# Output projection from a block-diagonal y, and one semaphore for each step's h

### What is the reference?

```python
def _L0_cond_ref(x, conv_w, conv_b, Wp, bp, Ws, bs, A_log, dt_log, Wo, bo):
    ...
    def step(state, inputs):
        u_t, b_t, c_t = inputs
        state = decay * state + dt * b_t * u_t
        return (state, c_t * state)
    ...
    y = jnp.swapaxes(ys, 0, 1)
    return y @ Wo + bo

def _L1_cond_ref(x, h0, Wx, Wh, b):
    xW = jnp.einsum('ntd,dh->nth', x, Wx) + b
    def step(h_prev, xw_t):
        h_next = jnp.tanh(h_prev @ Wh + xw_t)
        return (h_next, h_next)
    _, hs = jax.lax.scan(step, h0, jnp.swapaxes(xW, 0, 1))
    return jnp.swapaxes(hs, 0, 1)

x = x + _L0_cond_ref(x, cond_1024[:, None, :], ...)
x = x + _L1_cond_ref(x, cond_1024, ...)
```

### Which lines change?

The two zero-padded copies of Wo become one tile with Wo stacked twice, and the zeros move to y: y gets two blocks along its free dimension, and each half j of the partitions is written to its own block. The output matmuls then take 256 columns each and are half as many. `scan_out` becomes two instructions over 64 partitions each. Besides, the two semaphores that counted h over the whole run become 32, one for each half m and step s, which count the blocks.

```diff
-        Wo_sb = sb("Wo_sb", [P, 2, D])
+        Wo_sb = sb("Wo_sb", [P, D])
...
-        y = sb("y", [P, STEPS, BH])
+        y = sb("y", [P, 2, STEPS, BH])
...
-        h_ready = [sem(f"h_ready{m}") for m in range(2)]
+        h_ready = [[sem(f"h_ready{m}_{s}") for s in range(STEPS)] for m in range(2)]
...
+        def wait_h(engine, m, n, s):
+            engine.wait_ge(h_ready[m][s], n + 1 + (s == STEPS - 1))
...
-                    pool.wait_ge(h_ready[m], 1 + 8 * (i + 1))
+                    wait_h(pool, m, i // 2, part * 8 + 7)
...
-                nc.scalar.activation(h[:, m, s, :].rearrange("p (j b) -> p j b", j=2), src, ACT.Tanh).then_inc(h_ready[m], 1)
+                nc.scalar.activation(h[:, m, s, :].rearrange("p (j b) -> p j b", j=2), src, ACT.Tanh).then_inc(h_ready[m][s], 1)
...
-                to = x1_ps.rearrange("p (m j n) -> p m j n", m=2, j=2)
-                for j in range(2):
-                    for c in range(P // w):
-                        at = m * P + c * w
-                        last = nc.tensor.matmul(to[c * w:(c + 1) * w, m, j, :], Wo_sb[:, j, at:at + w],
-                                                y[:, :, :].rearrange("p t b -> p (t b)"),
-                                                start=True, stop=True, skip_group_check=True)
+                for c in range(P // w):
+                    at = m * P + c * w
+                    last = nc.tensor.matmul(x1_ps[c * w:(c + 1) * w, m * COLS:(m + 1) * COLS], Wo_sb[:, at:at + w],
+                                            y[:, :, :, :].rearrange("p j t b -> p (j t b)"),
+                                            start=True, stop=True, skip_group_check=True)
...
             with pe.Fori(0, BLOCKS) as n:
+                turn = n + 1
                 for s in range(STEPS):
-                    pe.wait_ge(h_ready[0], n * 16 + (s + 1))
+                    pe.wait_ge(h_ready[0][(s - 1) % STEPS], turn)
                     step(s, 0, 0)
-                    pe.wait_ge(h_ready[1], n * 16 + (s + 1))
+                    pe.wait_ge(h_ready[1][(s - 1) % STEPS], turn)
...
-            nc.vector.memset(Wo_sb[N:P, 0, :], 0.0).then_inc(Wo_zeroed, 1)
-            nc.vector.memset(Wo_sb[0:N, 1, :], 0.0).then_inc(Wo_zeroed, 1)
+            nc.vector.memset(y[N:P, 0, :, :], 0.0).then_inc(y_zeroed, 1)
+            nc.vector.memset(y[0:N, 1, :, :], 0.0).then_inc(y_zeroed, 1)
...
-                nc.vector.scalar_tensor_tensor(out=y[:, :, :].rearrange("p t b -> p b t"),
-                                               in0=z_tanh[:, :].rearrange("p (b t) -> p b t", b=BH),
-                                               scalar=logs_sp[:, 1:2], in1=state[:, :, 1:],
-                                               op0=ALU.mult, op1=ALU.mult).then_inc(y_ready, 16)
+                for j in range(2):
+                    half = slice(j * N, (j + 1) * N)
+                    nc.vector.scalar_tensor_tensor(out=y[half, j, :, :].rearrange("p t b -> p b t"),
+                                                   in0=z_tanh[half, :].rearrange("p (b t) -> p b t", b=BH),
+                                                   scalar=logs_sp[half, 1:2], in1=state[half, :, 1:],
+                                                   op0=ALU.mult, op1=ALU.mult).then_inc(y_ready, 8)
```

More of the change, by code:

```diff
@@ L122, in build @@
         shifts_ready = sem("shifts_ready")
-        Wo_zeroed = sem("Wo_zeroed")
+        y_zeroed = sem("y_zeroed")
         diag_ready = sem("diag_ready")
@@ L312, in _ @@
             for j in range(2):
-                act.dma_start(Wo_sb[j * N:(j + 1) * N, j, :], Wo).then_inc(Wo_in, 16)
+                act.dma_start(Wo_sb[j * N:(j + 1) * N, :], Wo).then_inc(Wo_in, 16)
             def evacuate(k):
@@ L352, in _ @@
                 nc.scalar.activation(h[:, k, STEPS - 1, :], params[:, V_TAPS + k * TAPS:V_TAPS + (k + 1) * TAPS],
-                                     ACT.Copy).then_inc(h_ready[k], 1)
+                                     ACT.Copy).then_inc(h_ready[k][STEPS - 1], 1)
             act.wait_ge(logs_act, 1)
@@ L521, in _ @@
             pe.wait_ge(Wo_in, 32)
-            pe.wait_ge(Wo_zeroed, 2)
+            pe.wait_ge(y_zeroed, 2)
             pe.wait_ge(bp_ready, 1)
@@ L610, in prefill @@
                     if n:
-                        dve.wait_ge(h_ready[m], STEPS * n + 1)
+                        wait_h(dve, m, n - 1, STEPS - 1)
                     else:
@@ L770, in add_last_half @@
                     for m in range(2):
-                        dve.wait_ge(h_ready[m], 1 + 8 * i + until)
+                        wait_h(dve, m, BLOCKS - 1, 7 + until)
                         ins = nc.vector.tensor_tensor(
```

### What did one profiled run look like?

The page is one execution under the profiler, slowest core; times in us unless marked ns, Lnnn a source line. Parts: engine busy times, 40 slices in busy tenths (PEclk is TensorE's granted clock), DMA queues, the critical chain, the costliest instruction groups (busy, mean ns, idle before and its releaser), DMA issues.

```text
span 214.8 us, 24624 instructions
## 1 busy us (share of the span) xinstructions
PE 201.0 (94%) x11272; PEld 168.7 (79%) x11272; DVE 164.7 (77%) x481; ACT 131.9 (61%) x684; POOL 34.7 (16%) x91
## 2 busy tenths in 40 slices
PE   7899766999999999999999999999999999999995
PEld 6667555787888879797979787888879797979784
DVE  1777977689899898999898989899998999243201
ACT  2352632767666676767585767676676767585442
POOL 2000020121212111111212121212111111212110
PEclk9999988999999999999999999999999999999999
DMA  5998124665544836292727563564536012000000
GB/s 186 367 392 345 30 83 127 224 235 205 183 136 158 283 84 246 67 342 71 268 75 271 170 238 105 189 226 150 193 97 240 31 30 69 24 24 26 26 24 24
DMA packets 15157, 33.63 MB, mean 157 GB/s; under 512 B 1440, under 2 KB 10400, under 8 KB 13600
## 3 DMA queue, kind: packets, MB, share of 16 engines
q1 hardware_dynamic: 14544, 32.51, 44.5%
q10 hardware_dynamic: 592, 0.89, 1.2%
HBM read 29.20 MB, written 4.19 MB: 155 GB/s over the span
## 4 chain that ended last, share of the span: by engine, by line
PE 82%; DVE 2%; issue 2%; ACT 1%; DVEq 0%
PE psum L478 38%; PE psum L469 14%; PE psum L429 12%; PE psum L459 7%; PE psum L438 7%; PE psum L448 4%; ACT h L382 1%; DVE conv_acc L728 1%; DVE y L681 0%; DVE state L673 0%; DVE conv L728 0%; DVE state L660 0%; DVE out_sb L772 0%; DVE z_log L644 0%; DVE z_log L651 0%
## 5 line engine op out<-in xcount | busy, mean ns | idle before, releaser
L478 PEld LDWEIGHTS psum<-h,Wxh_sb 128*32 128x32 f32 x8192 | 115.4, 110 | 35.6 <-ACT h L382 30.5
L478 PE MATMUL psum<-h,Wxh_sb 128*32 128x16 f32 x8192 | 124.5, 186 | 8.0 <-ACT h L382 2.6
L382 ACT ACTIVATE h<-psum 128x16 f32<-128x16 f32 x512 | 88.0, 184 | 67.7 <-PE psum L478 57.2
L728 DVE SCALAR_TENSOR_TENSOR conv_acc<-x_sb,params,conv_acc 128x256 f32<-128x256 f32 x168 | 76.4, 507 | 0.2
L469 PE MATMUL psum<-x,Wxh_sb 128*32 128x128 f32 (+1 forms) x1032 | 48.2, 275 | 0.0
L285 POOL TENSOR_TENSOR out_sb<-x,h 128x128 f32<-128x128 f32 x62 | 30.3, 510 | 88.9 <-ACT h L382 88.9
L429 PE MATMUL psum<-slots,diag 128*32 128x256 f32 x512 | 40.2, 381 | 0.0
L696 DVE SCALAR_TENSOR_TENSOR x<-psum,params,x_sb 128x128 f32<-128x128 f32 x64 | 19.4, 345 | 13.7 <-PE psum L478 9.8
L335 ACT ACTIVATE z_sq<-z_exp,shifts 128x128 f32<-128x128 f32 x64 | 24.8, 393 | 0.1
L469 PEld LDWEIGHTS psum<-x,Wxh_sb 128*32 128x32 f32 (+1 forms) x1032 | 24.6, 111 | 0.2 <-issue 0.2
L459 PE MATMUL psum<-y,Wo_sb 128*32 128x128 f32 (+1 forms) x520 | 22.4, 282 | 0.4 <-DVE y L681 0.4
(11 more groups left out here) (53 smaller groups left out, 100.5 us busy)
## 6 DMA issues: line engine op xcount, KB each, us to landing
slots<-in_x SPq DMA_DIRECT2D x12, 1280.0 KB, 5.7
out_dram<-out_sb SPq DMA_DIRECT2D x32, 128.0 KB, 1.7
x_sb<-in_xp SPq DMA_DIRECT2D x7, 512.0 KB, 6.8
x_now<-in_xb SPq DMA_DIRECT2D x14, 256.0 KB, 2.6
early<-in_x_first SPq DMA_DIRECT2D x3, 512.0 KB, 8.8
third<-in_x SPq DMA_DIRECT2D x2, 640.0 KB, 11.9
slots<-in_x SPq DMA_DIRECT2D x4, 320.0 KB, 3.1
early<-in_x_first ACTq DMA_DIRECT2D x1, 512.0 KB, 5.4
```

The costliest lines, as they stand in the source:

```text
L382: nc.scalar.activation(h[:, m, s, :].rearrange("p (j b) -> p j b", j=2), src, ACT.Tanh).then_inc(h_ready[m], 1)
L478: last = nc.tensor.matmul(to[q * Q:(q + 1) * Q], Wh_sb[:, k, at:at + Q], before, start=False, stop=k == 1, skip_group_check=True)
L728: ins = nc.vector.scalar_tensor_tensor(out=(conv if last else conv_acc)[:, k, :, :], in0=x_sb[:, k, :, first:first + JCOLS], scalar=params ...
```

### What were the times without the change?

| What | Value |
|---|---|
| time, median of 3 runs | 217.83 us (216.97 to 218.66) |
| the profiled execution: its time | 216.66 us |
| the profiled execution: span | 214.8 us |
| TensorE matmul, busy in the span | 201.0 us (94%) |
| VectorE, busy in the span | 164.7 us (77%) |
| VectorE, busy in 92 to 104 us of the span | 11.05 of 12.00 us |
| TensorE, busy in 92 to 104 us | 11.76 of 12.00 us |
| TensorE's waits for the tanh, 55 to 200 us | 2.1 us in total, 12 times, longest 0.2 us |
| recurrence matmuls (L478), output matmuls (L459) | 8192 records, mean 186 ns; 520 records, mean 282 ns |
| y on VectorE (L681), 55 to 200 us | 13 times, mean 460 ns |

### Did it help?

The kernel now needs 1.2% more time.

The kernel after took 219.67 us, median of 4 runs (219.27 to 219.84); the kernel before, in the runs beside it, 217.4 us (216.04 to 218.66). The ratio is 1.0117, with a 95% interval from 1.0077 to 1.0158: slower by 2.3 us. The ratios in this document are estimated from fast executions alone and are not the quotient of the two medians (1.0104 here). The profiled execution of after took 219.27 us with a span of 217.5 us, against 216.66 and 214.8 us before.

The account below looks back on a forecast made before the run. The prediction took TensorE to set the pace inside the loop, at 0.72 us for a step with full background work. Its sum was 217.8 + 0.5 (y at the start) - 0.3 (cheaper issue, slack) = 218.0 us, range 215.6 to 219.3.

Parts of the forecast that it names:

- In the middle of the run that is hidden: VectorE, mid-run: y as two instructions adds about 0.4 us a block, hidden since y ends 102.69, output matmuls start 103.31.
- The idle 0.54 us of VectorE ahead of its residual: VectorE mid-run, before its next residual: idle time given as second reason that y's extra 0.4 us is hidden.
- The output matmuls cost and save nothing: TensorE in the loop: half as many output matmuls, twice the columns; streamed columns count, so nothing expected.
- The semaphores count 0: TensorE's 32 waits on h per pass: an addition ahead of each goes; counted 0, up to 2 us open.
- The rival that the prediction named: Additions stall TensorE's sequencer some 15 ns in each of 256 steps: about 214 us; faster by over 1% got 0.22.
- The start: Start of the run: the chain runs through y into TensorE, so y's extra time is not hidden, +0.4 to +0.8 us.
- The 0.3 us that the prediction took off for cheaper issue and slack: Deduction in the forecast sum, set against the start's added time: -0.3 us.
- The sum: Whole kernel: 217.8 + 0.5 - 0.3 = 218.0 us; within 1% was given 0.66.

### Why was the prediction wrong?

The forecast was no change, 218.0 us in a range of 215.6 to 219.3; measured were 219.67 us, slower by 1.17%. The main cause is that y, written by two instructions in 0.93 us instead of by one in 0.46 us, comes too late for TensorE's wait on it, which stands ahead of the recurrence matmuls of step 8. Each steady pass of the loop grew from 11.51 to 11.69 us, which with one pass of 11.83 us makes 2.4 us in 13 passes. The split of y alone, in the kernel before, gave passes of 11.78 us and 220.87 us (217.25 us for the kernel before beside it); the changed kernel with that wait moved behind step 8's matmuls gave passes of 11.51 us and 216.54 us.

- **"In the middle of the run that is hidden"**, said of the extra time of y: this step failed. The extra time of y was sized rightly (about 0.4 us forecast, 0.47 us measured). But the prediction took y's deadline from the start of the output matmuls, its readers, 0.62 us after y ended. In the program the wait on y is issued at the end of step 7. Step 8's recurrence matmuls, which don't read y, stand behind that wait and were held by it: moving it behind them brought the pass from 11.69 back to 11.51 us. They began 0.25 us after y ended, so the room was at most 0.25 us, not 0.62 us, and 0.47 us did not fit. The sum closes: step 8 still needs 0.05 us after y, so it starts 0.47 - 0.25 + 0.05 = 0.27 us later (0.28 us measured), and 0.10 us of that comes back in the next step, which leaves 0.18 us a pass. The idle 0.54 us of VectorE ahead of its residual, given as the second reason, bears on what follows y, not on whether y is in time.
- **The output matmuls cost and save nothing**: right. With the 256-column matmuls kept and y in one instruction, the pass took 11.51 us; eight records of 256 columns took 0.43 us, sixteen of 128 had taken 0.44 us.
- **The semaphores count 0**: right for the steady passes of the kernel before, whose waits end with the tanh: with the semaphores alone the pass stayed at 11.51 us. (The prediction counted an addition for each of 32 waits of a pass; the trace has one in each of 14 steps.) Not so in the changed kernel. There, with the counters put back, step 8 began 0.13 us after y, with the semaphores 0.05 us after it, and each pass took 11.77 us instead of 11.69 us, 1 us more over the loop. The trace has the register addition of the counted wait at that place, behind the wait on y. The rival that the prediction named, additions that stall TensorE in each of 256 steps, did not come out in the steady passes; they cost where the wait on y had just held TensorE up, a wait that the forecast did not see.
- **The start**: forecast at 0.4 to 0.8 us. The first output matmuls came 0.60 us later (17.54 against 16.94 us), those of the next pass 0.81 us later (31.04 against 30.23 us), and at 45 us 0.2 us was left. One trace of each kernel can't price this term: the first output matmuls stood anywhere from 16.25 to 17.91 us in the seven traces, with the split alone at 16.78 us, ahead of the kernel before. The 0.3 us that the prediction took off for cheaper issue and slack had no row behind it, and no run measured it by itself.
- **The sum** then had nothing for 13 passes, of which twelve grew by 0.18 us and one by 0.31 us.

What stays open: the kernel with the semaphores alone, the one with y in one instruction and the one with the moved wait were each faster than the kernel before by 0.3 to 0.6% (intervals from 0.1 to 0.9%) and 1 us or more below the time expected of them, with the same 11.51 us a steady pass. So the gain lies outside the steady passes, and no run took it apart; the traces don't settle it, as at 45 us two of the three are ahead of the kernel before (45.28 and 45.41 against 45.73 us) and the one with the moved wait is behind it (45.88 us).

### What carries over to other kernels?

The deadline of a result is the first instruction that stands behind the wait on it in the reader's queue, whether or not that instruction reads it; read the room from there, and put a wait directly ahead of its first reader. The elementwise instruction here cost as much over half the partitions as over all (449 against 460 ns), so zeros moved from a constant weight into a tile that is rewritten each pass double the work on that tile. A counted wait's arithmetic cost nothing in the steady passes where TensorE waited for nothing but the tanh (11.51 us with and without it), and 0.08 us where a wait on y had just held TensorE up.

### What did the runs show that was not expected?

The clock of TensorE in the start differed between runs of much the same program. The windows of 25 to 29, 29 to 34 and 34 to 38 us (engines' busy time, then the granted clock, DMA share and GB/s) of the kernel before:

```profile
25.00:29.00 4.00, 2.09 (x127) 1.62 (x117) 3.83 (x11) 1.15 (x7) 0.00 (x0) 1.00 0.34 86
29.00:34.00 5.00, 3.99 (x141) 3.48 (x141) 3.18 (x10) 1.42 (x8) 1.11 (x3) 0.66 0.37 99
34.00:38.00 4.00, 2.30 (x136) 2.21 (x140) 2.66 (x7) 0.87 (x5) 0.00 (x0) 1.00 0.44 113
```

and of the kernel after:

```profile
25.00:29.00 4.00, 2.61 (x142) 1.90 (x130) 3.93 (x12) 1.64 (x9) 0.00 (x0) 1.00 0.32 88
29.00:34.00 5.00, 2.52 (x148) 2.04 (x149) 4.50 (x13) 1.56 (x9) 1.17 (x3) 1.00 0.33 91
```

A mean of 0.66 of full speed means that before ran at the lower of the two levels, 1.2 GHz, for a good part of the stretch; after held 2.4 GHz. The first matmuls behind the wait for y, before and after:

```profile
29.81 0.59 PE L478 MATMUL psum<-h,Wxh_sb 128*32 128x16 f32 x31 [1.87 <-DVE y L681]
```

```profile
30.77 0.44 PE L481 MATMUL psum<-h,Wxh_sb 128*32 128x16 f32 x32 [2.27 <-DVE y L687]
```

TensorE had idled 1.87 us for y just before its slow matmuls, and 2.27 us in the kernel after, where the clock did not fall; with the semaphores alone it idled 1.88 us there and kept the full clock. So the length of that one gap did not decide it. The price is to be seen where both ran the same output matmuls of that pass: from one step's matmuls to the next 1.21 and 1.28 us before (29.81, 31.02, 32.30), 0.71 and 0.72 us after (30.77, 31.48, 32.20), so after gained 1.06 us in two steps. What that is worth at the end of the start stays open: with y in one instruction and the full clock all through, the pass from 29.93 to 45.41 us was as long (15.47 us) as that of the kernel before (15.51 us), as other waits of TensorE followed, the longest 1.91 us. The Trainium skill, "TensorE: Matmul & The Clock Gate", section "What's actually happening", says that the clock is gated by how busy the array has been lately, at one of two levels; both levels are seen here.
